# Tokens sorted into a fixed DRAM region per expert, and results scattered straight to their token rows

### What is the reference?

```python
x = x + attention(layernorm(x))                 # 16 heads, head dim 8
a = layernorm(x).reshape(4096, 128)
scores = a @ router                             # (4096, 8)
vals, idx = top_k(scores, 1)
gates = sigmoid(scatter(vals, idx))             # 0 where not chosen
routed_in[e] = gates[e] * a
mid[e] = silu(routed_in[e] @ w1[e]) * (routed_in[e] @ w3[e])     # hidden size 352
routed = sum over e of mid[e] @ w2[e]
shared = silu(a @ ws1) * (a @ ws3) @ ws2
x = x + shared + routed
```

### What does the change do?

Each expert gets a fixed DRAM region of 4096 rows, one tile of slack between regions, so that a token's row in it is the expert's start plus its count so far, over both phases. The stream has 17 tiles in its first part, which are full tiles of batch rows 0 to 2, and 22 open ones in its second; 39 in all. Two tables give each slot its expert and its first row, and SyncE reads that row number into a register to load the tile. The regions are cleared in 13 pieces (263 blocks of 64 KB in place of 46). A second DRAM array holds the token number of each region row; GpSimd fills it with one indirect transfer per token tile (14 behind the attention, 3 and 7 between the steps of the last rows' routing, 8 behind the last scatter of inputs). SyncE loads the 128 token numbers of each slot, GpSimd scatters each result tile from a ring of 8 buffers to its token rows, and eight plain transfers read them back. The hidden products of a routed tile have the weights as the stationary side, from a copy that VectorE makes of the expert's w1 and w3 (704 columns) for each tile, so that the second turning falls away. The routing of the last tiles sits one or two tiles earlier, on two PSUM banks.

```diff
@@ -49,9 +49,16 @@
 FC = 3
 PHASES = range(0, EARLY * CT), range(EARLY * CT, T)
-SLOTS = tuple(len(tiles) + E - 1 for tiles in PHASES)
-FIRST_SLOT = 0, SLOTS[0]
-NT = sum(SLOTS)
+IDS_FIRST, IDS_MIDDLE, IDS_LAST = range(0, 14), range(14, 17), range(17, EARLY * CT)
+FULL_TILES = -(-(len(PHASES[0]) * P - E * (P - 1)) // P)
+NT = T + E - 1
+SLOTS = FULL_TILES, NT - FULL_TILES
+FIRST_SLOT = 0, FULL_TILES
+REGION = T * P
+REGIONS = E * REGION + (E - 1) * P
+Y_RING = 8
+CLEARS = 13
+CLEAR = -(-(REGIONS // P) // CLEARS)
 INVERT_AT = {(b + 1) * NG * STEPS + 5: b for b in range(B - 1)}
 HEADS_AT = {(b + 1) * NG * STEPS + 8: b for b in range(B - 1)}
@@ -74,15 +81,16 @@
 TILES = len(STREAM)
 AT = {tile: u for u, tile in enumerate(STREAM)}
 INVERT_LAST = 5
-PROJECT = {12: NCH - 2, 13: NCH - 1}
-TURN2 = {17: NCH - 2, 20: NCH - 1}
-ROUTE = {18: NCH - 2, 21: NCH - 1}
-CHOOSE_LAST, GATE_LAST, COUNT_LAST, PLACE_LAST, TABLE_LAST = 22, 23, 23, 24, 25
+PROJECT = {11: NCH - 2, 12: NCH - 1}
+TURN2 = {15: NCH - 2, 18: NCH - 1}
+ROUTE = {16: NCH - 2, 19: NCH - 1}
+CHOOSE_LAST, GATE_LAST, COUNT_LAST, PLACE_LAST, TABLE_LAST = 20, 21, 22, 23, 25
+LAST_BANK = {NCH - 2: 4, NCH - 1: 5}
 FINAL_PARTS = [slice(4 * k, 4 * k + 4) for k in range(T // 4)]
 EARLY_PARTS = len(PHASES[0]) // 4
 FINAL_FROM = AT["shared", S_FIRST + S_MIDDLE] + 1
-LAG = 5
+CONSTS = 10
 def preln_attention_moe_kernel(nc, x_in, w_q, w_k, w_v, w_o, router, w1, w3, w2, ws1, ws3, ws2, out):
@@ -99,8 +107,9 @@
     o_invs = nc.dram_tensor("o_invs", (B, 2, H, CH), F32, kind="Internal").ap()
-    x_sorted = nc.dram_tensor("x_sorted", (NT * P, D), F32, kind="Internal").ap()
-    y_sorted = nc.dram_tensor("y_sorted", (NT * P, D), F32, kind="Internal").ap()
+    x_region = nc.dram_tensor("x_region", (REGIONS, D), F32, kind="Internal").ap()
+    token_of = nc.dram_tensor("token_of", (REGIONS, 1), mybir.dt.int32, kind="Internal").ap()
+    routed = nc.dram_tensor("routed", (T * P + REGIONS, D), F32, kind="Internal").ap()
     with ExitStack() as ctx:
         def sb(name, shape, dt):
@@ -162,10 +171,14 @@
         xT_sb = piece(0, P)
         xs_sb = piece(2 * P, P)
-        y_sb = piece(4 * P, P)
-        silu_sb = piece(6 * P, FC * P)
-        g_sb = piece(6 * P + 2 * FC * P, F)
-        gT_sb = piece(6 * P + 2 * FC * P + 2 * F, FC * P, 3)
+        silu_sb = piece(4 * P, FC * P)
+        w13_copy = q_aug[:].rearrange("p a h s -> p (a h s)").bitcast(F32)[:, 0:2 * 2 * F].rearrange(
+            "p (r n) -> p r n", r=2)
+        gT_sb = piece(4 * P + 2 * FC * P, FC * P, 3)
+        y_sb = piece(4 * P + 5 * FC * P, P, Y_RING)
+        slot_ids = sb("slot_ids", [P, Y_RING], mybir.dt.int32)
+        token_ids = sb("token_ids", [P, T], mybir.dt.int32)
         zeros = sb("zeros", [P, P], F32)
         not_before = sb("not_before", [P, P], BF16)
         ones = sb("ones", [P, P], BF16)
...
@@ -464,12 +484,11 @@
             sp.dma_start(w2_v[tail:P, 0:E, FC - 1, :], w2[:, (FC - 1) * P:F, :].rearrange("e f d -> f e d")
                          ).then_inc(ffn_w_loaded, 16)
             sp.dma_start(w2_v[tail:P, E, FC - 1, :], ws2[(FC - 1) * P:F, :]).then_inc(ffn_w_loaded, 16)
-            x_blocks = x_sorted.rearrange("(j p) d -> p j d", p=P)
+            x_blocks = x_region.rearrange("(j p) d -> p j d", p=P)
             def clear_rows(k):
-                n = -(-NT // (2 * NG))
-                blocks = slice(k * n, min((k + 1) * n, NT))
+                blocks = slice(k * CLEAR, min((k + 1) * CLEAR, REGIONS // P))
                 sp.dma_start(x_blocks[:, blocks, :], zeros[:].rearrange("p (o d) -> p o d", o=1).broadcast_to(
                     [P, blocks.stop - blocks.start, D])).then_inc(zero_rows, 16)
@@ -518,7 +537,10 @@
                     if not (last and g == NG - 1):
                         sp.wait_ge(max_kept, b * NG + g + 2)
                         load_max_rows(sp, (g + 1) % NG)
-                    if b < 2:
+                    if at == 0:
+                        sp.wait_ge(consts, CONSTS)
+                        sp.dma_start(token_of.rearrange("(p i) o -> p (i o)", p=P), no_token[:]).then_inc(no_tokens, 16)
+                    if b * NG + g < CLEARS:
                         clear_rows(b * NG + g)
             for b in range(B - 1):
@@ -527,26 +549,31 @@
             move_half(HALVES - 1)
             gather_heads(B - 1)
-            def load_sorted(j):
+            def load_slot(j):
+                if j in FIRST_SLOT:
+                    phase = FIRST_SLOT.index(j)
+                    sp.wait_ge(scattered[phase], 16 * len(PHASES[phase]))
+                    sp.wait_ge(table_ready, phase + 1)
+                base = sp.value_load(tile_base[0:1, j:j + 1], min_val=0, max_val=REGIONS - P)
                 if j >= 2:
                     sp.wait_ge(xsT_psum, j - 1)
-                sp.dma_start(xs_sb[:, j % 2, :], x_sorted[j * P:(j + 1) * P, :]).then_inc(xs_loaded[j % 2], 16)
-            def store_y(j):
-                sp.wait_ge(y_copied, j + 1)
-                sp.dma_start(y_sorted[j * P:(j + 1) * P, :], y_sb[:, j % 2, :]).then_inc(y_stored[j % 2], 16)
+                sp.dma_start(xs_sb[:, j % 2, :], x_region[bass.ds(base, P), :]).then_inc(xs_loaded[j % 2], 16)
+                if j in FIRST_SLOT:
+                    sp.wait_ge(ids_out[phase], 16 * len(PHASES[phase]))
+                if j >= Y_RING:
+                    sp.wait_ge(y_stored[j % Y_RING], 16 * (j // Y_RING))
+                sp.dma_start(slot_ids[:, j % Y_RING:j % Y_RING + 1], token_of[bass.ds(base, P), :]
+                             ).then_inc(ids_loaded[j % Y_RING], 16)
             sp.wait_ge(pv_done, ALL_STEPS)
-            for arrived, first, n, tiles in zip(scattered, FIRST_SLOT, SLOTS, PHASES):
-                sp.wait_ge(arrived, 16 * len(tiles))
-                for j in range(first, first + n):
-                    load_sorted(j)
-                    if j >= LAG:
-                        store_y(j - LAG)
-            for j in range(NT - LAG, NT):
-                store_y(j)
+            for j in range(NT):
+                load_slot(j)
+            for r in range(Y_RING):
+                sp.wait_ge(y_stored[r], 16 * len(range(r, NT, Y_RING)))
+            routed_tiles = routed[0:T * P, :].rearrange("(t p) d -> p t d", p=P)
+            for k, tiles in enumerate(FINAL_PARTS):
+                sp.dma_start(gathered[:, tiles, :], routed_tiles[:, tiles, :]).then_inc(gathered_in[k], 16)
             for k, tiles in enumerate(FINAL_PARTS):
                 sp.wait_ge(final_ready, k + 1)
                 sp.dma_start(out_tiles[:, tiles, :], x_sb[:, tiles, :]).then_inc(stored, 16)
...
@@ -668,8 +700,12 @@
                                    ).then_inc(gated_pool, 1)
             def scatter(t):
-                pool.indirect_dma_start(out=x_sorted, out_offset=bass.IndirectOffsetOnAxis(ap=row[:, t:t + 1], axis=0),
+                pool.indirect_dma_start(out=x_region, out_offset=bass.IndirectOffsetOnAxis(ap=row[:, t:t + 1], axis=0),
                                         in_=gated[:, t, :], in_offset=None).then_inc(scattered[t // n_early], 16)
+            def place_id(t):
+                pool.indirect_dma_start(out=token_of, out_offset=bass.IndirectOffsetOnAxis(ap=row[:, t:t + 1], axis=0),
+                                        in_=token_ids[:, t:t + 1], in_offset=None).then_inc(ids_out[t // n_early], 16)
             for n in range(ALL_STEPS):
                 g, s = divmod(n, STEPS)
@@ -689,15 +725,21 @@
                     for t in range(0, n_early, TB):
                         gate_rows(t, t + TB)
                     pool.wait_ge(gated_pool, n_early // TB)
-                    pool.wait_ge(zero_rows, 16 * 2 * NG)
                     pool.wait_ge(rows_ready, 1)
                     for t in PHASES[0]:
                         scatter(t)
+            pool.wait_ge(no_tokens, 16)
+            for t in IDS_FIRST:
+                place_id(t)
             scale_heads(NCH - 2)
             scale_heads(NCH - 1)
+            for t in IDS_MIDDLE:
+                place_id(t)
             normalise_rows(NCH - 2)
             normalise_rows(NCH - 1)
+            for t in IDS_LAST:
+                place_id(t)
             pool.wait_ge(gate_ready, 2)
             gate_rows(n_early, T)
             pool.wait_ge(gated_pool, n_early // TB + 1)
@@ -705,16 +747,15 @@
             for t in PHASES[1]:
                 scatter(t)
-            def gather(t, slots):
-                pool.indirect_dma_start(out=gathered[:, t, :], out_offset=None, in_=y_sorted[0:slots * P, :],
-                                        in_offset=bass.IndirectOffsetOnAxis(ap=row[:, t:t + 1], axis=0)
-                                        ).then_inc(gathered_in[t // 4], 16)
-            for tiles, slots in zip(PHASES, (SLOTS[0], NT)):
-                pool.wait_ge(y_stored[0], 16 * ((slots + 1) // 2))
-                pool.wait_ge(y_stored[1], 16 * (slots // 2))
-                for t in tiles:
-                    gather(t, slots)
```

(194 more changed lines are left out.)

3 lines of the change are left out of this document (removed).

### What does the profiler show before the change?

How to read it: one execution, slowest core, us unless ns; L and a number is a source line. 1 busy time by engine, 2 the same in 40 slices (tenths; PEclk the granted TensorE clock), 3 DMA queues, 4 the chain that set the end, 5 groups by cost and what they waited for, 6 DMA issues and landing times. The chain is left out here.

```text
span 884.1 us, 20298 instructions
## 1 busy us (share of the span) xinstructions
PE 842.2 (95%) x7804; PEld 351.0 (40%) x7804; DVE 722.0 (82%) x935; ACT 681.1 (77%) x1339; POOL 182.1 (21%) x360
## 2 busy tenths in 40 slices
PE   6898999999999999999999999999999998999997
PEld 4433222222222322222232222223232598778787
DVE  6799999999999899999989999998971155544445
ACT  3375999999998999999889999988999623433431
POOL 5165000000014000001400000140026413400274
PEclk9799999999999999999999999999999999999999
DMA  5553920312222021122202012200001210222234
GB/s 147 122 132 103 259 62 5 59 35 32 60 59 59 5 59 38 30 54 58 42 5 42 22 28 42 59 6 5 6 6 46 65 34 1 63 58 60 70 102 135
DMA packets 60398, 50.23 MB, mean 57 GB/s; under 512 B 11952, under 2 KB 49936, under 8 KB 60304
## 3 DMA queue, kind: packets, MB, share of 16 engines
q1 hardware_dynamic: 58088, 44.55, 21.3%
q0 software_dynamic: 2048, 4.20, 1.7%
q10 hardware_dynamic: 168, 0.20, 0.1%
HBM read 29.38 MB, written 19.14 MB: 55 GB/s over the span
## 5 line engine op out<-in xcount | busy, mean ns | idle before, releaser
L1284 DVE TENSOR_REDUCE neg_max<-ps 128x1 f32<-128x1024 f32 x512 | 586.4, 1212 | 17.7 <-PE ps L953 16.8
L796 ACT ACTIVATE probs<-ps 128x512 f32<-128x512 f32 x1024 | 554.1, 597 | 34.8 <-PE ps L967 21.9
L1022 PE MATMUL ps<-probs,v_aug 128*32 128x256 f32 x4096 | 327.0, 391 | 12.4 <-ACT o_rows L840 5.9
L953 PE MATMUL ps<-k_aug,q_aug 48*128 48x512 bf16 x1024 | 306.7, 384 | 5.3 <-DVE neg_max L1284 3.4
L967 PE MATMUL ps<-q_aug,k_aug 51*128 51x512 bf16 x1024 | 306.2, 382 | 1.8 <-DVE max_parts L1306 1.1
L1022 PEld LDWEIGHTS ps<-probs,v_aug 128*32 128x32 f32 x4096 | 81.0, 107 | 221.2 <-issue 118.0
L967 PEld LDWEIGHTS ps<-q_aug,k_aug 51*128 51x128 bf16 x1024 | 61.0, 93 | 206.0 <-ACT probs L796 174.3
L854 ACT ACTIVATE probs<-ps 128x352 f32<-128x352 f32 (+1 forms) x78 | 37.0, 475 | 52.1 <-PE ps L1134 39.6
L1464 DVE TENSOR_TENSOR probs<-probs,ps 128x384 f32<-128x384 f32 x32 | 17.6, 553 | 66.4 <-ACT probs L854 41.7
L1473 DVE TENSOR_TENSOR probs<-probs,ps 128x352 f32<-128x352 f32 x46 | 24.0, 521 | 56.3 <-ACT probs L854 54.7
L953 PEld LDWEIGHTS ps<-k_aug,q_aug 48*128 48x128 bf16 x1024 | 57.4, 94 | 27.0 <-DVE neg_max L1284 23.4
(11 more groups left out here) (128 smaller groups left out, 502.2 us busy)
## 6 DMA issues: line engine op xcount, KB each, us to landing
q_parts<-probs SPq DMA_DIRECT2D x24, 128.0 KB, 2.3
k_parts<-probs SPq DMA_DIRECT2D x24, 128.0 KB, 2.4
probs<-x_sorted SPq DMA_DIRECT2D x46, 64.0 KB, 1.9
y_sorted<-probs SPq DMA_DIRECT2D x46, 64.0 KB
q_aug<-q_parts SPq DMA_DIRECT2D x30, 96.0 KB
k_aug<-k_parts SPq DMA_DIRECT2D x30, 96.0 KB
w<-L_ffn_w_eDF SPq DMA_DIRECT2D x2, 1408.0 KB, 8.0
x_sorted<-zeros SPq DMA_DIRECT2D x7, 384.0 KB, 2.8
```

The costliest lines, as they stand in the source:

```text
L796: act.activation(probs[:, n % 2, head_at(n, p), :], ps[:, ring_bank("scores", n, p), :], ACT.Exp).then_inc(exp_done, 1)
L953: mm = pe.matmul(ps[:, tr_bank(w) + half, :], q_aug[rows, g % NG, pair, t * P:(t + 1) * P], k_aug[rows, g % NG, pair, half * CH:(half + 1) ...
L1022: mm = pe.matmul(ps[32 * j:32 * j + 32, ACC, queries], v_aug[:, g % 2, t, j, :], probs[:, n % 2, j, queries], start=(t == 0 and part == 0) ...
L1284: dve.tensor_reduce(neg_max[:, w // UNITS % 2, u:u + 1], ps[:, tr_bank(w):tr_bank(w) + 2, :], mybir.AxisListType.XY, ALU.max, negate=True) ...
```

### How long did it take before?

| what | value |
|---|---|
| median of 3 runs | 886.54 us (883.26 to 896.65) |
| profiled execution, its own time | 885.94 us |
| its span | 884.1 us |
| granted TensorE clock, mean | 0.994 |
| PE busy over the span | 842.2 us (95%) |
| DVE busy | 722.0 us (82%) |
| ACT busy | 681.1 us (77%) |
| POOL busy | 182.1 us (21%) |
| PE, stretch 780 to 840 us | 60.00 us busy of 60 |
| DVE, the same stretch | 25.92 us |
| POOL, the same stretch | 4.83 us |
| load of a sorted tile, 64 KB, issue to landing | 1.9 us |
| copy of 384 columns from PSUM by VectorE | 550 ns |

### What was expected?

TensorE was to bound the part after the attention: 39 tiles of 2.12 us (83, not 106), a stall of about 11, last turning at 843, then 27.5 plus 3: span 873.5, with the median's offset 875 us, range 863 to 886.

### What happened to the run time?

New time over old: 1.068, so slower.

The kernel takes 946.43 us (median of 4 runs, 940.5 to 953.94) against 887.95 before (median of 4): a ratio of 1.068, 95% interval 1.058 to 1.079. The forecast was 875 us, in 863 to 886.

The account below looks back on a forecast made before the run.

Parts of the forecast that it names:

- The step that failed: On GpSimd behind the attention: one indirect transfer issued per 1.27 us, 16 instead of 8 ahead of the first result scatter.
- 16 transfers: GpSimd's indirect transfers ahead of the first result scatter, 20 us, so that it goes out near 777 and lands near 779.5.
- the stall at tile 9: TensorE waits about 11 us: tile 9 wanted near 771, loaded near 781.5, after SyncE's wait for the first result scatter.
- A routed tile: TensorE's work per tile after the attention: 2.12 us instead of 2.30, without the gated product's transposes; 39 tiles, not 46.
- The weight copy: VectorE's copy of 704 columns per routed tile, estimated at 0.8 us, replacing one of 0.55 and fitting in 2.12.
- The end behind the last turning: From the last turning to the end of the span: 27.5 us before, plus 3 for VectorE waiting on results read back.
- The way in which the time was to end on the other side: Indirect transfers or clearing collide with VectorE's copies and attention loads: tile 2.6 us, stall 15, about 898 us; chance 0.07.

### Why the kernel is slower, where 875 us had been forecast

**The main cause: 4-byte writes side by side in DRAM.** The kernel went from 888 to 946 us because the token numbers, 4 bytes each, are scattered by 32 indirect transfers to neighbouring places: tokens of one expert get neighbouring rows, and so neighbouring integers. With the transfers left out the kernel took 872.5 us. With the same transfers at the same places, but the integers 64 bytes apart in an array that nobody reads, it took 878.8 us; with only the distance set back to 4 bytes, 926.4 us. Each of these runs with the integers in another array is a single one; the changed kernel and the one without the transfers had four runs each. It is not the size of a write (4-byte writes 512 bytes apart 878.7 us, whole rows of 512 bytes 880.1 us) nor the number of transfers.

**What it does to others.** The writes hold up other transfers. The 64 KB load of the softmax sums, from which the reciprocals for the last heads are formed, landed 16.1 us after its issue instead of 3.5, and was issued 22.3 us behind the store ahead of it, not 1.7. So the last heads were scaled 27.3 us later (746.5, not 719.2 us); the shared tiles waited with them, since VectorE works in order and stood at the sums. After that, the wait for the 24th transfer of token numbers (landed 25 us behind its issue) kept SyncE from loading the second routed tile, which was turned 39.2 us after TensorE was free for it. Seven of these transfers, issued back to back from 765.2 us, were all there at 797.9: 4.7 us for each, where GpSimd issues one per 1.27 us. That is 36 ns for each of 128 integers, if they went one by one, which is worked out and not seen.

The Trainium skill, "DMA: Bandwidth & Descriptors", Specifications, gives 512 bytes as the least for full rate and says that below it the DMA engine does a read-modify-write. The runs bear out no cost of that for these transfers as long as the writes lie apart (878.7 against 880.1 us with full rows); they would fit it if such updates of one place had to wait for each other, which no run shows. The Trainium skill, "DMA: Bandwidth & Descriptors", Back-pressure in remote DMA, says of another kind of transfer that stalled writes stall the other queues of their DMA engine too; the load of 3.5 us that took 16.1 looks like it, but no run here tells a stalled engine from a busy memory.

**The step that failed.** The forecast priced an indirect transfer by what GpSimd takes to issue it, 1.27 us, and let it land some 2.5 us later, about as one of 512-byte rows does (2.2 us in the kernel before). By that price 16 transfers, 8 of gated rows and 8 of token numbers, were 20 us of GpSimd. The other 24 transfers of token numbers were put at nothing, with the words that the stall at tile 9 (the routed tiles are counted from 0) hides what comes before it. What the runs showed in its place: transfers of token numbers written side by side land at 4.7 us each, not at 1.27, and while they are under way the loads beside them take 16 to 24 us, where 64 KB took 3.5 us and 1.9 before. The first 14 stood in GpSimd's idle time ahead of the reciprocals and cost GpSimd nothing, but the reciprocals came 27.3 us later; the wait for the 24th kept SyncE from loading the second routed tile.

**What held.** A routed tile was to fall from 2.30 to 2.12 us; from one turning (its first step on TensorE) to the next it is 2.12 us once the holes, TensorE's long waits, are over. The weight copy was put at 0.8 us from copies of 384 columns of 0.55 us (in proportion to its 704 columns it would have been 1.0), takes 0.53, and fits. The stall at tile 9 was foreseen, because SyncE loads the token numbers of tile 8 only after the first scattered result has landed, and tile 9 was to be turned at 781.5 us; with the integers 64 bytes apart that turning is at 781.25 us. That it is so near is in part luck. The scatter of the last inputs began 2.3 us earlier than the forecast had it and the 16 transfers took 21.4 us, not 20; of the 11 us of stall 6.5 came, and 3.2 more for VectorE's tables and the weight copy behind them, which had no term in the sum. In the changed kernel itself that stall is gone, since the larger holes come first. The end behind the last turning, where VectorE waits for results to be read back, was put at 3 us more than before and is 5.7 (in the run with 64 bytes between, 4.5). In that run the whole is 878.8 us, 4 us over the 875 that had been forecast, with the integers spread in another array and no result scattered to its own row: what else was in the sum came out within 4 us as a whole.

**The way in which the time was to end on the other side** was a collision of indirect transfers or clearing with VectorE's copies and the attention's loads, a tile of 2.6 us and a stall of 15, 898 us. It had a chance of 0.07, and one part of it came: indirect transfers did collide with the attention's last loads, those of the softmax sums, and the reciprocals alone came 27.3 us later. The rest did not: the tile stayed at 2.12 us, and the attention ended at 695.5 us, 2.1 us earlier than before, with 263 cleared blocks in place of 46. The collision came by where the indirect transfers write and not by how many there are.

**What stays open.** The change took 946.4 us, the run with the same writes side by side in another array 926.4. Of the 68 us between the change and the writes 64 bytes apart, the distance explains 48. The load of the sums already landed 8 us later in the change (736.0 against 728.0 us), and the 24th transfer 12.7 us later (797.9 against 785.2), both ahead of any reading of the array. It was not the results going to scattered rows: the first of them is issued at 837.6 us, the last hole ends at 839.5, and from the last turning to the end the two are alike (33.3 and 33.4 us). The other 20 may lie in where the array lies in memory, for a part in the reading of it by SyncE, or in the spread of runs (the four of the change go from 940.5 to 953.9 us). None of this was tried. Nor does a run tell writes to the same 64 bytes from writes crowded in a small stretch of memory, or show a kernel that reads its token numbers back from an array with 64 bytes between them.

### What carries over to other kernels?

Look at where scattered small writes land, not only at how many and how large they are: an index array filled in by an indirect transfer, 4 bytes to an entry and neighbours written close in time, cost 48 us here for 32 transfers that keep the issuing engine for some 41, and 64 bytes between the entries took that away in an array that nobody read. Price a transfer by its landing and by what the loads beside it come to, never by the idle time of the engine that issues it; here the gap in which GpSimd waited for a load looked free for 14 transfers, and it was that load that they delayed.

### What the hardware did that was not expected

- 4-byte scattered writes: with 64 or 512 bytes between them a transfer of 128 landed in 2.3 us, like 128 rows of 512 bytes; side by side, seven in a row needed 4.7 us each. The whole kernel took 878.8, 885.4 and 926.4 us at 64, 16 and 4 bytes (one run each), and at 16 bytes a transfer landed in 3.9 us.
- In the stretch where they hold the others up, the view of the DMA shows next to nothing: in the changed kernel 700 to 718 us has a mean busy share of 1.4% and 0 GB/s, and 713 to 720 us not one packet, while a store of 8 KB issued at 697.6 took 15.6 us to land. A DMA that looks idle can be blocked.
